# Wider fill products on TensorE, and the value arrays' constants written by VectorE

### What does this kernel compute?

```python
x = _layernorm(x + _L0_attn_ref(x, ...))       # differential attention, rotary keys and queries
x = _layernorm(x + _L0_xattn_ref(x, ctx, ctx, ...))
x = _layernorm(x + _L0_ffn_ref(x, ...))        # top 2 of 8 experts, 128 -> 512 -> 128
x = _layernorm(x + _L1_attn_ref(x, ...))       # delta rule
x = _layernorm(x + _L1_xattn_ref(x, ctx, ctx, mask, ...))
x = _layernorm(x + _L1_ffn_ref(x, ...))        # three routers, 12 experts
return x
```

### What does the change do?

`keep_busy` issues products of up to 384 columns, three of the former ones in each, over the columns of the `keys` tile (the input and two weight arrays) in place of the input's 128 columns alone. A count of 3 becomes one product, 7 becomes three (384, 384 and 128 columns), and 1 stays one. The zeros and ones of `v_sb` move from GpSimd to VectorE, where they stand behind the `zeros` tile and around the first write of `same_seq`.

```diff
                 def keep_busy(bank, count):
 
-                    for _ in range(count):
-                        pe.matmul(bank[:, 0:P], of["wk"], of["x_t"], start=True, stop=True)
+                    for begin in range(0, count, 3):
+                        width = P * min(count - begin, 3)
+                        pe.matmul(bank[:, 0:width], of["wk"], keys[:, 0:width], start=True, stop=True)
...
                 dve.memset(zeros[:], 0.0).then_inc(zeros_ready, 1)
+                for a in (A0, X0, X1):
+                    ins = dve.memset(v_sb[a][:], 0.0)
+                ins.then_inc(v_zero, 1)
                 dve.memset(same_seq[:], 0.0).then_inc(same_set, 1)
+                dve.wait_ge(v_zero, 1)
+                for a in (A0, X0, X1):
+                    for f in range(2):
+                        at = f * (WIDTH[a] + 1) + WIDTH[a]
+                        ins = dve.memset(v_sb[a][SEQ * f:SEQ * (f + 1), :, :, at:at + 1], 1.0)
+                ins.then_inc(v_ones, 1)
                 dve.wait_ge(same_set, 1)
...
-                for a in (A0, X0, X1):
-                    ins = pool.memset(v_sb[a][:], 0.0)
-                ins.then_inc(v_zero, 1)
-                pool.wait_ge(v_zero, 1)
-                for a in (A0, X0, X1):
-                    for f in range(2):
-                        at = f * (WIDTH[a] + 1) + WIDTH[a]
-                        ins = pool.memset(v_sb[a][SEQ * f:SEQ * (f + 1), :, :, at:at + 1], 1.0)
-                ins.then_inc(v_ones, 1)
-                pool.wait_ge(v_ones, 1)
                 pool.wait_ge(in_queries, 16)
```

### Where does the old version spend its time?

How to read it: one execution, slowest core, us unless ns; L and a number is a source line. 1 busy time by engine, 2 the same in 40 slices (tenths; PEclk the granted TensorE clock), 3 DMA queues, 4 the chain that set the end, 5 groups by cost and what they waited for, 6 DMA issues and landing times. The chain is left out here.

```text
span 91.6 us, 1943 instructions; the slowest of 8 cores (91.0 to 92.5 us)
## 1 busy us (share of the span) xinstructions
PE 80.0 (87%) x714; PEld 61.6 (67%) x714; DVE 57.0 (62%) x199; ACT 31.4 (34%) x84; POOL 23.8 (26%) x65
## 2 busy tenths in 40 slices
PE   4959899899998999999999889999975699999930
PEld 1433678575767999999999566676633466667920
DVE  2087994288636699988889567428103672795831
ACT  5036604439655322211222034314150341493000
POOL 7226164498520000000002775022100000530020
PEclk9999999999999999999999999999999999999995
DMA  1999999999999998326000000001470000000000
GB/s 29 231 197 291 307 319 311 286 311 336 352 279 306 321 335 345 144 61 154 18 0 0 0 4 7 0 0 73 164 213 23 0 0 0 0 0 0 0 0 29
DMA packets 3673, 12.47 MB, mean 136 GB/s; under 512 B 464, under 2 KB 976, under 8 KB 3664
## 3 DMA queue, kind: packets, MB, share of 16 engines
q1 hardware_dynamic: 3504, 12.09, 43.3%
q10 hardware_dynamic: 160, 0.26, 0.9%
HBM read 11.22 MB, written 1.13 MB: 135 GB/s over the span
## 5 line engine op out<-in xcount | busy, mean ns | idle before, releaser
L531 PE MATMUL wide<-x_t,moe 128*128 128x128 f32 x128 | 17.1, 279 | 0.4 <-ACT x_t L1121 0.4
L531 PEld LDWEIGHTS wide<-x_t,moe 128*128 128x128 f32 x128 | 15.9, 192 | 0.7 <-ACT x_t L1121 0.5
L338 PE MATMUL bank<-zeros 128*128 128x512 bf16 (+2 forms) x39 | 11.5, 350 | 1.2 <-DVE zeros L837 1.2
L1264 POOL TENSOR_TENSOR rstd<-var,neg_half 128x1 f32<-128x1 f32 x6 | 3.4, 563 | 28.9 <-DVE squares L784 20.0
L1175 ACT ACTIVATE silu<-wide 128x512 f32<-128x512 f32 x8 | 4.8, 595 | 14.1 <-PE wide L531 14.1
L723 DVE TENSOR_REDUCE row_max<-wide 128x4 f32<-128x256 f32 x12 | 4.8, 418 | 6.9 <-PE wide L658 6.1
L518 PE MATMUL bank<-moe,hidden 128*128 128x128 f32 x64 | 8.4, 277 | 0.0
L1341 POOL TENSOR_TENSOR key_bias<-rel_skew,mask_row 128x512 f32<-128x512 f32 x2 | 2.2, 1111 | 22.7 <-DVE moe L834 22.7
L518 PEld LDWEIGHTS bank<-moe,hidden 128*128 128x128 f32 x64 | 7.8, 192 | 0.1
L894 DVE TENSOR_TENSOR hidden<-silu,wide 128x512 f32<-128x512 f32 x8 | 5.5, 686 | 1.1 <-PE wide L531 0.5
L372 PE MATMUL wide<-diff,probs 128*128 128x128 f32 x24 | 4.8, 295 | 1.3 <-ACT probs L1111 1.0
(11 more groups left out here) (319 smaller groups left out, 161.2 us busy)
## 6 DMA issues: line engine op xcount, KB each, us to landing
moe<-in_moe SPq DMA_DIRECT2D x8, 768.0 KB, 17.6
w<-in_w SPq DMA_DIRECT2D x2, 768.0 KB, 27.0
rel_dram<-rel_pad SPq DMA_DIRECT2D x4, 260.0 KB, 6.4
rel_skew<-rel_dram SPq DMA_DIRECT2D x6, 128.0 KB, 2.9
cross<-in_cross SPq DMA_DIRECT2D x1, 680.5 KB, 7.6
rel<-in_rel SPq DMA_DIRECT2D x1, 626.5 KB, 9.8
delta<-in_delta SPq DMA_DIRECT2D x1, 352.5 KB, 8.3
rel_skew<-rel_dram ACTq DMA_DIRECT2D x2, 128.0 KB, 4.5
```

Of the source, the lines that this page charges most:

```text
L338: pe.matmul(bank[:, 0:width], zeros[:, 0:P], zeros[:, 0:width], start=True, stop=True)
L531: mm = pe.matmul(wide[:, at, c * P:(c + 1) * P], moe[e][:, begin + c * P:begin + (c + 1) * P], x_t[N_X0][:], start=True, stop=True)
```

### How fast was the old version?

| what | value |
|---|---|
| time, median of 3 | 94.84 us (94.19 to 94.91) |
| the profiled execution's own time | 94.92 us |
| its span on the page (the cores) | 91.6 us (91.0 to 92.5) |
| TensorE products, busy | 80.0 us (87%), 714 instructions |
| TensorE weight loads, busy | 61.6 us (67%), 714 instructions |
| VectorE, busy | 57.0 us (62%), 199 instructions |
| ScalarE, busy | 31.4 us (34%), 84 instructions |
| GpSimd, busy | 23.8 us (26%), 65 instructions |

### What did the forecast say?

Up to about 22 us the prediction took a chain to bound the kernel: loads, VectorE's rotation, TensorE's scores, softmax, TensorE's turn. Constants fitting idle time and equally long fills summed to about 0: 94.8 us, range 94.1 to 95.4 us.

### Did it help?

New time over old: 0.9887, so faster.

The changed kernel took 93.16 us (92.48 to 93.89) against 94.88 us (93.70 to 96.96) for the kernel before: ratio 0.9887, 95% interval 0.9844 to 0.9931, some 1.1 us faster. The predicted time was 94.8 us, no change. (Ratios compare undisturbed executions only, so they can differ from the ratio of two medians.)

The account below looks back on a forecast made before the run.

Parts of the forecast that it names:

- the constants fit in VectorE's idle time: At the kernel's start: VectorE idles 3.54 us before the rotation; new work of some 2.1 us ends near 3.8 us.
- three fills take as long as one wide one: On TensorE: three narrow fills, 0.67 us to the next product; one 384-column fill, two passes, 0.66 us: the same.
- the seven fills end ahead of the softmax in either form: On TensorE from 19.90 us: 1,792 columns need 1.54 us either way; the turn waits for the softmax until 21.80 us.
- TensorE's clock stays as it was: On TensorE: the clock stays as it was, because the busy time does.
- Fewer weight loads save nothing, since they were hidden behind the columns: In TensorE's fills: fewer weight loads were claimed to save nothing, as the columns already hid them.
- the sum of about 0: Whole kernel: nothing added on the path and nothing saved; within 1% was given 0.74.
- a slower VectorE could delay the rotation: At the start: fills at twice the estimated cost delay the rotation 0.8 us, giving 95.6 us; slower by over 1%: 0.12.

### Why was the prediction wrong?

**The main cause.** The change made the kernel 1.1% faster (ratio 0.9887, interval 0.9844 to 0.9931) because its fills are 12 passes fewer, so 12 weight loads and 12 products, in TensorE's instruction stream; the runs show no other reason. The stream is fetched by DMA in packets of 16 KB, which the profile lists under the queue q8. In the fifth stage each core writes its relative scores to device memory and reads them back in two halves, and TensorE waits for both. Before, the fifth packet of instructions started 2.7 us after the cores issued this read-back, in the midst of the data, and held one DMA engine for 0.95 to 1.4 us; the last data came late, and TensorE's products on the second half started 5.5 us after the issue. With 12 passes fewer ahead of it the packet starts 4.3 us after the issue, when most of the data are through, and the products start at 5.0 us.

That the length of the stream counts, and not the fill, is shown by two kernels: the wide fills with twelve other products split in two, so that the stream was as long as before, measured 0.9998; twelve fills of zeros in one pass each, narrow ones replaced and no wide one used, measured 0.9929. That the length acts through the packet is read from the traces, and no run moved this packet alone. On core 3 before, the last ten packets of the read-back ran one after another from the moment the instruction packet ended. In the profiled executions of the four kernels with the long stream the products on the second half started 5.1 to 6.1 us after the issue, on 30 cores (two with a mean granted clock of 0.96 are left out); with the short stream, on 32 cores, 4.3 to 6.0 us, 22 of them before 5.1 us.

That q8 carries TensorE's stream follows from the runs: the packet moved when TensorE's stream alone was changed, and stayed where it was, 3.0 us behind the issue, when only VectorE's and GpSimd's streams changed. The Trainium skill, "Runtime: NRT & Kernel Launch", section "Instruction fetch mechanics", says that an engine's sequencer fetches its stream through a DMA queue of its own in blocks of 16 KiB, 256 instructions. The page of the profile agrees, with five q8 packets in 0.08 MB. The same section of the Trainium skill calls the cost of a block mostly hidden. Here the data behind it paid: on core 3 before, the last ten packets ran only when it had ended, 1.03 us after its start. On the order of packets, the Trainium skill, "DMA: Bandwidth & Descriptors", section "Queues, rings and completion order", says that a DMA engine takes turns between queues packet by packet and drains a packet before it switches. The trace does not name the engine that carries a packet; on core 3 before it fits, with the instruction packet from 68.51 to 69.54 us and the rest of the data from 69.53 us.

**Point by point.**

- That the constants fit in VectorE's idle time: right. VectorE's fills ended at 3.45 us where about 3.8 us was predicted, the three zero fills took 1.13 us (predicted 1.2) and the six columns 0.70 us (0.8), and alone they measured 1.0002.
- That three fills take as long as one wide one: right, 0.65 us against 0.67 us to the next product. That the seven fills end ahead of the softmax in either form: right, though they took 1.83 us narrow and 1.78 us wide where 1.54 us was estimated.
- That TensorE's clock stays as it was: right. The cores' mean granted clock was 0.990 to 1.000 of the full one before and after.
- "Fewer weight loads save nothing, since they were hidden behind the columns": this is the step that failed, and with it the sum of about 0. It is true of the fills' own time. But a pass is also a pair of instructions, and the sum had no term for the length of the stream. This term was worth some 1 us (ratio 0.9899 with the wide fills alone), 40 us downstream, on a wait for memory that the prediction never looked at.
- That a slower VectorE could delay the rotation: not seen. With the constants alone on VectorE the rotation started at 4.97 us in the median of the cores, 5.00 us before.
- The profile before could have shown the risk. It lists q8 and q14 as instruction queues, and the wait for the read-back as the longest idle time of TensorE in that stage (1.5 us on core 3). It could not have said, without a count of instructions, which way a shift would go.

**What stays open.** The other q8 packets moved too (from 30.1 to 32.6 us and from 40.0 to 42.1 us on core 0); no run moved the fifth one alone. From TensorE's first product on the queries to the scores of the fifth stage's attention the cores took 61.6 to 61.8 us with the long stream and 61.5 to 61.6 us with the short one (medians by kernel), so the earlier packets can have brought 0.1 to 0.2 us; from there to the routing product it is 11.6 to 12.0 us and 10.7 to 11.5 us. Over the 30 and 32 cores named above the medians of this last stretch are 11.8 and 11.3 us, and from the first product on the queries to the end 87.0 and 86.3 us: the stage with the read-back holds most of what the traces show. But the two ranges nearly touch, and each kernel has one profiled execution, so they do not divide the measured 1.1% to the tenth. Some cores wait for late packets without an instruction packet of q8 ahead of them; why was not tried. With the wide fills alone, on core 4, eight data packets of 2 KB that started 3.1 to 3.4 us after the issue took 1.0 to 1.3 us each, the instruction packet came at 4.08 us, and the products on the second half at 4.91 us.

### What carries over to other kernels?

An instruction that costs no time on its engine still takes a place in the stream, and in this kernel the stream arrived by DMA beside the data. Where a kernel waits for a trip through memory, look whether an instruction packet falls into it, and try to shift it: here twelve passes fewer ahead of it moved it by 1.5 us, and twelve more moved it back. And before a small gain is credited to what the edit does, run the edit with the old instruction count, and another edit with the new one.

### What was not expected of the hardware?

- A 16-KB instruction packet held one DMA engine for 0.9 to 2.1 us, where a 2-KB data packet took 0.08 us in the median; behind the instruction packet on core 3 before, four data packets took 0.19 to 0.23 us each by the trace's records.
- Twelve passes of TensorE fewer, ahead of 22 us, moved a fetch at 69 us by 1.5 us against the data it met.
